# Scores of cross attention in a decoder layer: high and low halves stacked in 24 rows through device memory

### What is the reference?

```python
def _L0_xattn_ref(query, key, value, Wq, Wk, Wv, Wo):
    EMBED_DIM, NUM_HEADS, DIM_K = 128, 16, 8
    q, k, v = proj(query, Wq), proj(key, Wk), proj(value, Wv)     # 16 heads of 8
    scores = jnp.einsum('bhqd,bhkd->bhqk', q, k) / jnp.sqrt(jnp.float32(DIM_K))
    attn = jax.nn.softmax(scores, axis=-1)
    x = jnp.einsum('bhqk,bhkd->bhqd', attn, v)
    return x.transpose(0, 2, 1, 3).reshape(b, -1, e) @ Wo.T
...
x = _layernorm(x + _L0_attn_ref(x, ...))
x = _layernorm(x + _L0_xattn_ref(x, ctx_1024, ctx_1024, ...))
x = _layernorm(x + _L0_ffn_ref(x, ...))
```

### Which lines change?

q's high and low halves are written to device memory and loaded back so that each group of 32 partitions holds, for head k, 8 rows of the high half, the same 8 rows again, and 8 rows of the low half (`q_st`). The keys are stacked alike, as high, low, high (`kst`). One matmul over 24 rows in each group then stands in place of the three passes, and the shift pass stays. The masked low half of the keys is gone, `q_hi` has two buffers and `q_lo` one in place of three, and three tiles (`ln_sum`, `fk_v` and `fk_m`, `y_out`) share the room of others.

```diff
-                nc.scalar.activation(ln_sum[:, :], su, ACT.Ln).then_inc(ln_out, 1)
-                act.wait_ge(ln_out, v + 1)
                 if v:
                     act.wait_ge(neg_out, v)
-                nc.scalar.activation(r_near[:, :], ln_sum[:, :], ACT.Exp, scale=-1.0).then_inc(near_out, 1)
+                nc.scalar.activation(r_near[:, :], su, ACT.Ln).then_inc(ln_out, 1)
+                act.wait_ge(ln_out, v + 1)
+                nc.scalar.activation(r_near[:, :], r_near[:, :], ACT.Exp, scale=-1.0).then_inc(near_out, 1)
...
-                    last.then_inc(keys_hi_out, 1)
+                    nc.scalar.copy(kept["k_rows"][:, 0, :], aux[1][:, 0:B * C]).then_inc(keys_hi_out, 1)
...
-                for k in range(4):
-                    last = V.scalar_tensor_tensor(
-                        out=kept["kx_lo"][:, :, k, :], in0=aux[1][:, 0:B * C].rearrange("p (b k) -> p b k", b=B),
-                        scalar=mask_s[:, k:k + 1], in1=kept["kx_hi"][:, :, k, :].bitcast(f32), op0=ALU.mult, op1=ALU.subtract)
-                last.then_inc(keys_out, 1)
+                V.tensor_tensor(kept["k_rows"][:, 1, :], aux[1][:, 0:B * C], kept["k_rows"][:, 0, :].bitcast(f32),
+                                ALU.subtract).then_inc(keys_out, 1)
...
+            for n in (0, 1):
+                sp.wait_ge((keys_hi_out, keys_out)[n], 1)
+                sp.dma_start(kept["k_dram"][n], kept["k_rows"][:, n, :].bitcast(f32)).then_inc(k_written, 16)
             cross(LAST - 1)
+            sp.wait_ge(k_written, 32)
+            for c, n in enumerate(STACK_K):
+                for g in range(4):
+                    sp.dma_start(kept["kst"][32 * g + 8 * c:32 * g + 8 * c + 8, :, :].bitcast(f32),
+                                 kept["k_dram"][n, 32 * g:32 * g + 32, :].rearrange("(k r) c -> r k c", r=8)
+                                 ).then_inc(k_stacked, 16)
             cross(LAST)
...
+STACK_K, STACK_Q = (0, 1, 0), (0, 0, 1)
...
+            def stack(b):
+
+                sp.wait_ge(hi_out, b + 1)
+                sp.dma_start(q_dram[b, 0], q_hi[:, b % 2, :].bitcast(f32)).then_inc(q_written, 16)
+                wait_taken(sp, f"q{b}")
+                sp.dma_start(q_dram[b, 1], q_lo[:, :].bitcast(f32)).then_inc(q_written, 16)
+                sp.wait_ge(q_written, 32 * (b + 1))
+                if b:
+                    sp.wait_ge(q_stacked, 16 * 12 * b)
+                if b >= 2:
+                    wait_filled(sp, f"s{b - 2}3")
+                for c, n in enumerate(STACK_Q):
+                    for g in range(4):
+                        sp.dma_start(q_st[32 * g + 8 * c:32 * g + 8 * c + 8, b % 2, :, :].bitcast(f32),
+                                     q_dram[b, n, 32 * g:32 * g + 32, :].rearrange("(k r) s -> r k s", r=8)
+                                     ).then_inc(q_stacked, 16)
+
+            for b in range(B):
+                stack(b)
...
-                    wait_taken(pe, f"q{b}")
-                    pe.wait_ge(keys_out, 1)
+                    pe.wait_ge(q_stacked, 16 * 12 * (b + 1))
+                    pe.wait_ge(k_stacked, 16 * 12)
...
-                for c, (lhs, rhs) in enumerate(((kx_hi, q_hi), (kx_hi, q_lo), (kx_lo, q_hi), (neg_sel, shift))):
-                    for g in range(4):
-                        dst, done = pairs[g // 2]
-                        ins = mm(dst[0:C, g % 2, :], lhs[GROUP[g], k, :] if c == 3 else lhs[GROUP[g], b, k, :],
-                                 rhs[GROUP[g], b % (2 if c == 3 else 3), :], start=(c == 0), stop=(c == 3))
-                        if c == 3 and g % 2:
-                            ins.then_inc(done, 1)
+                for g in range(4):
+                    rows = slice(32 * g, 32 * g + 24)
+                    mm(pairs[g // 2][0][0:C, g % 2, :], kst[rows, k, b * C:(b + 1) * C], q_st[rows, b % 2, k, :],
+                       start=True, stop=False)
+                for g in range(4):
+                    dst, done = pairs[g // 2]
+                    last = mm(dst[0:C, g % 2, :], neg_sel[GROUP[g], k, :], shift[GROUP[g], b % 2, :], start=False, stop=True)
+                    if g % 2:
+                        last.then_inc(done, 1)
```

More of the change, by code:

```diff
@@ L63, in self_attention @@
         p_sum = sb("p_sum", [128, 2, 2, S - T])
-        ln_sum = sb("ln_sum", [128, S // 2])
         r_near = sb("r_near", [128, S // 2])
@@ L68, in self_attention @@
         ones_r = sb("ones_r", [128, 128], f32r)
-        fk_v = sb("fk_v", [128, F])
-        fk_m = sb("fk_m", [128, F])
+        fk_v, fk_m = (kept["k_rows"][:, n, 0:F].bitcast(f32) for n in (0, 1))
         st = banks[:, 0:2, :]
@@ L93, in self_attention @@
         masked, added, product_out = sem("masked"), sem("added"), sem("product_out")
+        k_written, k_stacked = sem("k_written"), sem("k_stacked")
         crossed = [sem(f"crossed{n}") for n in (0, 1)]
@@ L375, in slot @@
                     for k in range(4):
-                        last = nc.scalar.activation(
+                        nc.scalar.activation(
                             kept["kx_hi"][:, :, k, :], aux[1][:, 0:B * C].rearrange("p (b k) -> p b k", b=B),
                             ACT.Copy, scale=mask_s[:, k:k + 1])
-                    last.then_inc(keys_hi_out, 1)
+                    nc.scalar.copy(kept["k_rows"][:, 0, :], aux[1][:, 0:B * C]).then_inc(keys_hi_out, 1)
                 if has(u - 1):
@@ L643, in _ @@
                     sp.dma_start(kept["x_s"][:, :, :, :], x_nat).then_inc(x_nat_in, 16)
+            for n in (0, 1):
+                sp.wait_ge((keys_hi_out, keys_out)[n], 1)
+                sp.dma_start(kept["k_dram"][n], kept["k_rows"][:, n, :].bitcast(f32)).then_inc(k_written, 16)
             cross(LAST - 1)
+            sp.wait_ge(k_written, 32)
[4 more added lines that the diff above has]
+                                 ).then_inc(k_stacked, 16)
             cross(LAST)
     signals = dict(o_out=o_out, neg_out=neg_out, product_out=product_out, exp_out=exp_out, max_out=max_out, bias_out=bias_out, keys_hi_out=keys_hi_out,
-                   keys_out=keys_out, x_out=x_out, prep=prep)
+                   keys_out=keys_out, k_stacked=k_stacked, x_out=x_out, prep=prep)
     return steps, signals
@@ L685, in rest_of_layer @@
         sb = lambda name, shape, dt=f32: ctx.enter_context(nc.sbuf_tensor(name, shape, dt))
[L687 to L690, removed]
+        x_s, kx_hi, kst, fkq, sc_r, sc_20, sc_p, neg_sel, halves, q_dram = (
+            kept[n] for n in "x_s kx_hi kst fkq sc_r sc_20 sc_p neg_sel halves q_dram".split())
+        o_out, neg_out, product_out, exp_out, max_out, bias_out, keys_hi_out, keys_out, k_stacked, x_out, prep = (
+            signals[n] for n in
+            "o_out neg_out product_out exp_out max_out bias_out keys_hi_out keys_out k_stacked x_out prep".split())
         r_s = sb("r_s", [128, B, NT, E])
@@ L698, in rest_of_layer @@
         x_t = sb("x_t2", [128, S])
-        q_hi = sb("q2_hi", [128, 3, S], f32r)
-        q_lo = sb("q2_lo", [128, 3, S], f32r)
+        q_hi = sb("q2_hi", [128, 2, S], f32r)
+        q_lo = sb("q2_lo", [128, S], f32r)
         top = sb("top", [128, 2, NT, 128])
@@ L704, in rest_of_layer @@
         shift = sb("shift2", [128, 2, S], f32r)
+        q_st = sb("q_st", [128, 2, 4, S], f32r)
         p_t = sb("p_t", [C, 4, 4, S])
@@ L717, in rest_of_layer @@
         y_b = sb("y_b", [128, S], bf16)
-        y_out = sb("y_out", [128, B, NT, E])
+        y_out = x_s
         place = {"n0": banks[:, 4, :], "n1": banks[:, 5, :], "x0": banks[:, 2:4, :], "x1": banks[:, 0:2, :],
@@ L728, in rest_of_layer @@
         top_out, zeroed, vx_out = sem("top_out"), sem("zeroed"), sem("vx_out")
+        q_written, q_stacked = sem("q_written"), sem("q_stacked")
         (stats_out, mv_out, var_out, pow_out, pool_scaled, dve_scaled, hi_out, cast_out, rs_out, up_out, v_out, power_out, quant,
@@ L836, in m @@
                 for g in (2 * part, 2 * part + 1):
-                    last = mm(dst[:, g % 2, 0:4 * C], q_hi[GROUP[g], b % 3, i * T:(i + 1) * T],
+                    last = mm(dst[:, g % 2, 0:4 * C], q_hi[GROUP[g], b % 2, i * T:(i + 1) * T],
                               kx_hi[GROUP[g], b, :, :].rearrange("p m k -> p (m k)"), start=True, stop=True)
@@ L932, in q @@
             def q(b):
-                if b >= 3:
-                    wait_filled(act, f"s{b - 3}3")
-                take(f"q{b}", q_hi[:, b % 3, :], done=hi_out)
+                if b >= 2:
+                    act.wait_ge(q_written, 32 * (b - 1))
+                    wait_taken(act, f"m{b - 2}7")
+                take(f"q{b}", q_hi[:, b % 2, :], done=hi_out)
             def r(b):
@@ L1102, in q @@
                 bank = BANK[f"q{b}"][0]
-                if b >= 3:
-                    wait_filled(dve, f"s{b - 3}3")
-                V.tensor_tensor(q_lo[:, b % 3, :], whole(bank), q_hi[:, b % 3, :].bitcast(f32), ALU.subtract
+                if b:
+                    dve.wait_ge(q_written, 32 * b)
```

(5 more changed lines are left out.)

### Where does the old version spend its time?

The page is one execution under the profiler, slowest core; times in us unless marked ns, Lnnn a source line. Parts: engine busy times, 40 slices in busy tenths (PEclk is TensorE's granted clock), DMA queues, the critical chain, the costliest instruction groups (busy, mean ns, idle before and its releaser), DMA issues.

```text
span 403.5 us, 11412 instructions
## 1 busy us (share of the span) xinstructions
PE 371.3 (92%) x4374; PEld 271.0 (67%) x4374; DVE 283.2 (70%) x926; ACT 240.9 (60%) x384; POOL 278.4 (69%) x370
## 2 busy tenths in 40 slices
PE   7889999999999999999999996999989999997821
PEld 5767777777766777667776884777777765553310
DVE  3777777777777677787777678665337537689796
ACT  2467677666766667766676664556131446779941
POOL 4499978987877778887788876678755504033775
PEclk9999999999999999999999999899999999999985
DMA  7121131111114111111111110111000000000001
GB/s 254 34 55 22 24 63 17 15 28 28 15 19 119 15 29 18 17 15 19 25 15 15 15 30 1 22 23 13 15 2 15 0 2 2 2 0 2 28 26 52
DMA packets 46853, 11.24 MB, mean 28 GB/s; under 512 B 39376, under 2 KB 45648, under 8 KB 46672
## 3 DMA queue, kind: packets, MB, share of 16 engines
q1 hardware_dynamic: 46656, 10.39, 13.8%
q10 hardware_dynamic: 144, 0.13, 0.1%
HBM read 5.12 MB, written 1.05 MB: 15 GB/s over the span
## 4 chain that ended last, share of the span: by engine, by line
PE 74%; DVE 11%; ACT 5%; issue 5%; DMA 2%; SPq 2%; POOL 0%; POOLq 0%; DVEq 0%; ACTq 0%
PE banks L200 15%; PE banks L167 14%; PE banks L249 9%; PE banks L814 8%; PE banks L221 5%; PE banks L173 5%; PE banks L149 4%; PE banks L858 3%; PE banks L871 2%; DVE unused L419 2%; PE banks L837 2%; DMA shift<-neg_max 2%; PE banks L185 2%; PE banks L794 1%; SPq L625 1%
## 5 line engine op out<-in xcount | busy, mean ns | idle before, releaser
L419 DVE CUSTOM_DVE_ANT_0 unused<-banks,neg_mask 128x512 bf16<-128x512 f32 (+3 forms) x256 | 112.6, 486 | 44.2 <-PE banks L149 43.8
L340 ACT ACTIVATE probs<-banks 128x768 f32<-128x768 f32 (+1 forms) x96 | 84.9, 884 | 65.6 <-PE banks L173 65.4
L200 PE MATMUL banks<-probs,v_nat 128*32 128x512 f32 (+3 forms) x1024 | 74.7, 433 | 0.0
L534 POOL TENSOR_SCALAR_AFFINE_SELECT probs<-probs 128x256 f32<-128x256 f32 x128 | 51.0, 411 | 21.9 <-ACT probs L340 21.4
L555 POOL TENSOR_TENSOR attn_t<-attn_t,r_neg 128x512 f32<-128x512 f32 x32 | 41.2, 1289 | 34.4 <-DMA r_neg<-r_neg 34.4
L200 PEld LDWEIGHTS banks<-probs,v_nat 128*32 128x32 f32 x1024 | 34.3, 110 | 38.1 <-issue 32.1
L1013 POOL TENSOR_TENSOR rstd<-var_e,halves 128x4 f32<-128x4 f32 (+1 forms) x16 | 14.3, 897 | 56.9 <-DVE var_e L1090 56.6
L167 PE MATMUL banks<-q_hi,k_hi 64*128 64x256 f32 (+3 forms) x256 | 44.0, 335 | 1.6 <-ACT probs L340 1.6
L173 PE MATMUL banks<-shift,ones_r 64*128 64x256 f32 (+3 forms) x256 | 42.4, 322 | 2.6 <-DMA shift<-neg_max 2.5
L347 ACT ACTIVATE attn_t<-banks 128x512 f32<-128x512 f32 x32 | 19.1, 597 | 39.4 <-PE banks L200 39.4
L167 PE MATMUL banks<-q_lo,k_hi 64*128 64x256 f32 (+3 forms) x256 | 42.1, 320 | 0.0
(11 more groups left out here) (135 smaller groups left out, 857.3 us busy)
## 6 DMA issues: line engine op xcount, KB each, us to landing
shift<-neg_max SPq DMA_DIRECT2D x256, 0.5 KB, 2.0
r_neg<-r_neg SPq DMA_DIRECT2D x64, 64.0 KB, 2.0
attn_t<-w_qkv SPq DMA_DIRECT2D x1, 1152.0 KB, 6.6
x_s<-x_nat SPq DMA_DIRECT2D x1, 1024.0 KB, 7.0
attn_t<-xT SPq DMA_DIRECT2D x3, 256.0 KB, 6.7
wo_s<-wo SPq DMA_DIRECT2D x1, 512.0 KB, 3.9
out<-y_out SPq DMA_DIRECT2D x2, 256.0 KB, 2.0
out<-y_out SPq DMA_DIRECT2D x4, 128.0 KB, 1.7
```

What stands on the lines that cost most here:

```text
L200: last = mm(o_ps[QUARTER[2 * part + h], j * T:S], v_nat[:, v // 2 % 2, j, v % 2, h * D + part * Q:h * D + (part + 1) * Q], p_of(v, j, h, 0 ...
L340: nc.scalar.activation(probs[:, v % 2, AT[j]:AT[j] + 2 * n].rearrange("p (h s) -> p h s", h=2), st[:, :, 0:n], ACT.Exp, scale=D ** -0.5).t ...
L419: last = V.tensor_tensor_reduce(out=unused[:, h, at:at + n], in0=max_banks(v, k)[:, h, at:at + n], in1=neg_mask[:, S - n:S], scale=-1.0, s ...
L534: return nc.gpsimd.affine_select(out=blk, in_=blk, compare_op=ALU.is_ge, fill=0.0, base=0, pattern=pattern + [[1, T]], channel_multiplier=-1)
```

### What were the times without the change?

| what | before |
|---|---|
| median of 3 runs | 405.13 us (404.32 to 405.29) |
| the profiled execution's own time | 405.49 us |
| its span in the trace | 403.5 us |
| granted TensorE clock, mean | 0.979 |
| PE busy | 371.3 us (92%) |
| DVE busy | 283.2 us (70%) |
| POOL busy | 278.4 us (69%) |
| ACT busy | 240.9 us (60%) |
| share of L858 (the passes of `s`) in the chain that ended last | 3% |

### Did it help?

Slower: a run takes 4.2% more time than it did.

The kernel takes 421.38 us after the change (421.29 to 423.96, 4 runs) against 405.21 us (404.32 to 405.38) in the same runs of the kernel before: a ratio of 1.042 (95% interval 1.038 to 1.046), 16.2 us slower. The span of the profiled execution grew from 403.5 to 419.5 us, and it carries the loss: 16.0 us.

A forecast was written before the change was run, and what follows sets the result against it. TensorE was taken to set the pace from 317 to 355 us, then VectorE to 368. Terms -4.6 - 0.8 + 3.0 = -2.4 us gave 402.7 us, 8 in 10 between 399.8 and 406.5 us.

The forecast's parts named there:

- Each block loses two passes of 0.23 us: Score blocks: two of four passes removed, passes following one another by 0.23 us, so a block loses about 0.46 us.
- this saves 4.6 us where TensorE is busy 37.6 of 38 us, and 0.8 us later: From 317 to 355 us some ten of sixteen blocks save 4.6 us; the other six save 0.8 us in all.
- VectorE takes over from 355 to 368 us, being busy 11.79 of 13.00 us: After the PE-bound stretch, VectorE sets the pace; six blocks there meet its chain and ScalarE's exponentials.
- the first batch is issued behind the transfers of r_neg, from about 309 us on: SyncE issues in order: q's transfers follow r_neg's, the last starting at 309.2 us, though q's low half is made from 302.7.
- the loads issue at 0.35 to 0.6 us each: SyncE, each batch of q: twelve loads, each taking 0.35 to 0.6 us to issue.
- the last load lands about 2 us after its issue, and the stop is 3.0 us: First score block: landing about 2.0 us, first batch at about 318 to 321 us, TensorE still 1 to 4, taken as 3.0.
- batch three arrives at 364 to 367 us, just ahead of its use: Last batch of q: low half made at 354.8 us, landing near 364 to 367 us, before use at 368 us.
- batches one and two: Middle batches of q: claimed to have several us to spare before their use.
- Slower only if each load costs 0.8 us or more: Strongest way to slower: first batch 6 us late, last 3 us late, ending near 408 us; chance of slower 0.21.

### Why the prediction missed

The prediction was 402.7 us, 2.4 us faster; the kernel takes 421.4 us. The main cause of the outcome is that q's stacked batches come late: TensorE stands still for 11.5 us at the first score block and 4.0 us at the last batch's. With q's writes, loads and waits left out and all else kept the kernel takes 405.2 us, the time before. Nothing pays for the stops: that kernel has the shorter passes, and it is no faster than the one before (0.998 to 1.003 of its time).

- **Each block loses two passes of 0.23 us.** Held: 0.93 us became about 0.5.
- **That this saves 4.6 us where TensorE is busy 37.6 of 38 us, and 0.8 us later.** This step failed. A full TensorE was read as a TensorE that alone sets the pace. Where a score block stands between two blocks of maxima that share a place in PSUM (the memory that matmuls write to), VectorE's reduction of the maxima, 0.80 us, already held the second one: from one to the other it was 1.30 us with four passes and 1.31 us with two and no transfers. Six new waits for a reduction, 2.6 us together, took most of what the shorter blocks gave up to the output projection of the first batch entry. From there to the last turning of maxima the path runs over VectorE, GpSimd and ScalarE, and was 0.4 us shorter. All in all the stretch from the first score block to the last turning of maxima got 1.0 us shorter without transfers, and 3.0 us with reductions over half of the keys in both kernels. Behind that the end came 1 to 2 us later, and the granted clock was lower: 0.50 from 364 to 370 us with two passes and no transfers, where it was 1.00 before. That the shorter passes are what lowered it was not shown. The Trainium skill (TensorE: Matmul & The Clock Gate, section "Part 1: The HAM clock gate") has 1.2 and 2.4 GHz as the two levels between which the clock goes by how busy the engine has been; the trace agrees with the levels, 0.50 and 1.00, and no run here varied the activity alone.
- **That VectorE takes over from 355 to 368 us, being busy 11.79 of 13.00 us.** The chain of waits bears it out, as it runs over ScalarE and VectorE from 355.9 to 365.6 us; the busy share does not, since TensorE is busy 11.92 us of the same stretch.
- **That the first batch is issued behind the transfers of r_neg, from about 309 us on.** Held: 308.7 us.
- **That the loads issue at 0.35 to 0.6 us each.** Just under its low end: 0.34 us.
- **That the last load lands about 2 us after its issue, and the stop is 3.0 us.** This step failed, and it is the term that cost most: the stop was 11.5 us. The landing was taken from transfers of 64 rows on 64 partitions. A load onto eight neighbouring partitions was another thing: the batch moved at 67 to 68 GB/s, and the last one was used 10 us after its issue. With the same rows put 3 partitions apart it was used 2.4 us after its issue. The second write added 2 us more, landing in 4.0 us in place of 2.0. Behind the stop the granted clock was 0.50 as well, and the next sixteen matmuls took 3.1 us in place of 2.0. The Trainium skill has a rule for the slow landing (SBUF — State Buffer, section "Door 1: The DMA port swizzle"): a transfer's rate goes with the ports that its partitions reach, four neighbouring partitions sharing one. Eight then reach two ports, by estimate 54 GB/s from that page's 27.2 for each. The trace agrees in that the same rows land faster when they are spread; its 67 to 68 GB/s lies above the estimate, and the measurement decides.
- **That batch three arrives at 364 to 367 us, just ahead of its use.** Failed by the same term, while batches one and two came in time, as foreseen: q's low half was written at 366.7 us in the slower kernel, 12.3 us before its use could have begun at 379.0, and the batch was used 16.2 us after that write.
- **Slower only if each load costs 0.8 us or more.** The way to slower came by landing, not by issuing. With the rows spread, issuing did become the limit, at 0.70 us for each load, and the kernel took 415.7 us with a single stop of 8.5 us.

### What carries over to other kernels?

Before pricing a transfer by another one's landing, compare the shape of the destination: here loads of 64 KB onto eight neighbouring partitions moved at 67 to 68 GB/s, and twelve of them in a row add up. Before booking the time of removed matmuls, ask of each wait that ends within them how much room it leaves; here a reduction of 0.80 us held the next block although TensorE counted as busy, so a block at half its length brought nothing where both blocks of maxima share a place in PSUM. A busy TensorE is no proof that it sets the pace: with the reductions alone cut to half of the keys, and all passes kept, the kernel before became 2.4 us faster. And a detour over device memory needs its whole length between the producer and the first use, for the first batch above all, as nothing ahead of it hides it: 18.7 us here, from the first write's issue to the first use.

### What did the runs show of the hardware?

Issuing a load took 0.34 us with its eight destination partitions next to one another and 0.70 us with them 3 apart, with the same bytes and the same source. The sixteen DMA engines were busy 92 us put together for a batch of twelve such loads in the first case, and 40 us in the second. Two writes of 256 KB to device memory issued 0.6 us apart landed 4.0 us after the second issue; behind a batch of loads such a write took up to 10.4 us to land. And the kernels with two passes in place of four ran part of the cross attention at the lower clock: without q's transfers it was 0.50 from 364 to 370 us, where it was 1.00 before, and sixteen matmuls took 3.57 us in place of 1.85. Which of the differences between the kernels brings that about was not tried.
